# Loading block 1's weight tiles straight into the place of their low halves

## The chip, the cores and the metric

The kernel runs on one core of a Trainium2 chip. The metric is the time of one execution in microseconds (us). Three runs of the kernel before gave 1268.77 to 1269.28 us, median 1268.92 us.

## The reference, cut to what matters

The whole computation is two blocks over x of 128 samples, 32 steps and 512 channels, in fp32. Each block adds to x what a conditioning layer and a feed-forward layer make of it. The change lies in block 1, whose feed-forward layer is a gated one with 1792 hidden units and rank-4 scales on each weight:

```python
def _L1_cond_ref(x, adapter_ids, base_weight, base_bias, lora_A_w, lora_B_w):
    result = jnp.einsum('bsd,od->bso', x, base_weight) + base_bias
    h = jnp.einsum('bsd,brd->bsr', x, lora_A_w[adapter_ids])
    return result + jnp.einsum('bsr,bor->bso', h, lora_B_w[adapter_ids])

def _anemll_linear(x, w, su, sv):
    return jnp.einsum('bsh,oh->bso', x, w * (su @ sv))

a = _anemll_linear(x, gate_w, gate_su, gate_sv)
b = _anemll_linear(x, up_w, up_su, up_sv)
out = _anemll_linear(jax.nn.silu(a) * b, down_w, down_su, down_sv)
```

## The kernel before, in words

Every fp32 operand of a matmul is split in two: a rounded high half, which ScalarE writes (`high`, line 656), and the rest as a low half, which VectorE subtracts (`low`, line 899). `split3` (line 1347) then multiplies high by high, high by low and low by high, so one product of a 128x512 weight tile is 12 matmuls of 512 columns. Everything below is about block 1, which starts near 290 us.

Block 0 has scaled the gate, up and down weights and stored them in DRAM. Block 1 takes the samples in four groups (g = 0 to 3). A group has three stages on TensorE:

- The unit stage makes z, the output of the conditioning layer, and from it fourteen blocks of combinations, seven products' worth, each split in high and low (`z_high`, `z_low`; the semaphore `z_split` counts them to 14).
- Seven pairs (p = 0 to 6) of hidden chunks. Gate and up of a pair are computed by a Strassen-like scheme with seven products (j = 0 to 6), one weight tile each. Products 0 to 3 write the four PSUM pairs BA, BD, BB, BC; products 4 to 6 accumulate into BA, BC and BD after ScalarE and VectorE have taken the first values out. ScalarE copies BA to s1 (line 848); VectorE makes u2 = s1 + BB (line 1282), u3 = u2 + BC (line 1289), and u3 + BD (line 1291, semaphore `c22_made`), then the SiLU factors are multiplied.
- The down stage: 28 tiles (a = 0 to 27), 14 for each half of the tokens, with the hidden activations split three tiles ahead (`act_high`, `act_low`, three buffers `act_r`).

So a group uses 77 weight tiles, 11 rounds of seven; tile q of the whole run lies in slot q mod 7. Before the change a round is loaded into `raw`, seven tiles of 256 KB, in two transfers of four and three tiles (`load_round`, line 506, on the queue of SyncE). ScalarE's `w_high(q)` (line 766) waits for the transfer and for TensorE to have used tile q - 7, and writes the high half into `w_r[:, j, 0]`; VectorE's `w_low(q)` (line 1187) writes the low half into `w_r[:, j, 1]` from `raw`. TensorE waits for `w_split` before each tile.

The order on each engine is written out by hand, and an engine does nothing out of order. ScalarE's `pair` (line 841) waits for product 0 and for all 14 parts of z, copies s1, splits tiles q+6 to q+9, and so on (q is the first tile of the pair); VectorE's `pair` (line 1272) has its `w_low` calls between the sums. In the down stage iteration a splits activation tile a+3, then weight tile a+6 (lines 872 and 1312). In group 0 alone tiles 0 to 5 are split within the unit stage. SyncE's queue is one list too: in the down stage it waits for the hidden tiles to be complete (`mul_done`), loads the residual of the first half (`load_res`), the next group's x (`load_xt`), further rounds, waits for the output of the first half, stores it (`store_out`), loads the second residual once the store has landed, and goes on.

Of the kernel before, what the change touches and what calls it, by code (L numbers as in the profile page):

```python
# [6 lines left out]
F32 = mybir.dt.float32  # L7
# [7 lines left out]
P = 128  # L15
BATCH, SEQ, DIM = 128, 32, 512
# [15 lines left out]
NG = BATCH // GS  # L32
# [6 lines left out]
PAIRS, PRODS = CH // 2, 7  # L39
TILES = PAIRS * PRODS + 2 * CH  # L40
ROUNDS = TILES // PRODS

LA, LC = 16, 32
PH_S, PH_C, PH_Q, NPH = 0, LA + 2, 2 * LA + 2, 2 * LA + 2 + LC
# [29 lines left out]
def wait(eng, sem, value):  # L74
    if value > 0:
        eng.wait_ge(sem, value)


def build(nc, t):
    ctx = ExitStack()  # L80
    with ctx:
        def sem(name):
            return ctx.enter_context(nc.semaphore(name))

        def place(name, shape, dt, offset):

            with ExitStack() as st:
                if offset:
                    st.enter_context(nc.sbuf_tensor(f"below_{name}", [P, offset // 4], F32))
                return st.enter_context(nc.sbuf_tensor(name, shape, dt))  # L90
# [80 lines left out]
        z_r = [place(f"z_r{n}", [P, PRODS, 2, 2, TOK], F32R, o) for n, o in ((0, 57344), (1, 0))]  # L171
        a_first = place("a_first", [P, UNITS, 8, KD * RANK1], F32, 8192)
        proj_raw = place("proj_raw", [P, KD, DIM], F32, 73728)
        raw = place("raw", [P, PRODS, DIM], F32, 114688)
        w_r = place("w_r", [P, PRODS, 2, DIM], F32R, 129024)
        act_r = [place(f"act_r{n}", [P, 2, TOK], F32R, 157696 + 4096 * n) for n in range(3)]
        t2 = place("t2", [P, 2, TOK], F32, 157696)
# [115 lines left out]
        zc_made = sem("z_combination_made")  # L293
        z_hi = sem("z_block_high")
        z_split = sem("z_block_split")
        w_in = [sem(f"weight_tiles{n}_in") for n in range(2)]
        w_hi = sem("weight_tile_high")
        w_split = sem("weight_tile_split")
        prod_done = sem("product_done")
# [74 lines left out]
        def _(sp):  # L374
# [131 lines left out]
            def load_round(g, r):  # L506

                n = ROUNDS * g + r
                for part, (j0, j1) in enumerate(((0, 4), (4, 7))):
                    wait(sp, w_split, PRODS * n if part else PRODS * (n - 1) + 4)  # L510
                    if r < PAIRS:
                        sp.dma_start(raw[:, j0:j1].rearrange("p j n -> p j n"),
                                     ws_d[r, :, j0:j1].rearrange("p j m n -> p j (m n)")).then_inc(w_in[part], 16)
                    else:
                        c = (r - PAIRS) % 2 * PRODS
                        sp.dma_start(raw[:, j0:j1], wd_d[c + j0:c + j1].rearrange("c p n -> p c n")
                                     ).then_inc(w_in[part], 16)

            def load_res(g, half):
# [13 lines left out]
            for g in range(NG):  # L533
                if g == 0:
                    load_round(0, 0)
                for r in range(1, PAIRS):
                    load_round(g, r)
                load_round(g, PAIRS)
                load_round(g, PAIRS + 1)
                sp.wait_ge(mul_done, 4 * PAIRS * (g + 1))  # L540
                load_res(g, 0)
                if g + 1 < NG:
                    load_xt(g + 1, 0)
                load_round(g, PAIRS + 2)
                if g + 1 < NG:
                    load_xt(g + 1, 1)
                load_round(g, PAIRS + 3)
                store_out(g, 0)
                load_res(g, 1)
                if g + 1 < NG:  # L550
                    load_round(g + 1, 0)
                store_out(g, 1)
# [101 lines left out]
        def _(act):  # L654
            def high(out, in_):
                return act.activation(out, in_, ACT.Copy)  # L656
# [109 lines left out]
            def w_high(q):  # L766

                n, j = divmod(q, PRODS)
                act.wait_ge(w_in[j >= 4], 16 * (n + 1))
                wait_tile_used(act, q - PRODS)  # L770
                high(w_r[:, j, 0], raw[:, j]).then_inc(w_hi, 1)

            def bg_high(g, u):
                act.wait_ge(b_in[b_home(g, u)], 16 * b_count(g, u))
# [29 lines left out]
            def unit_stage(g):  # L804
                if g == 0:
                    bg_high(0, 0)
                    bg_high(0, 1)
                hm_high(g, 0)
                hm_high(g, 1)
                for o in range(KD):  # L810
                    z_copy(g, 0, o)
                    z_high(g, o)
                for u in (2, 3):
                    hm_high(g, u)
                    bg_high(g, u)
                if g == 0:
                    for q in range(3):
                        w_high(q)
                z_copy(g, 1, 0)
                z_high(g, 4)  # L820
                z_copy(g, 1, 1)
                z_high(g, 5)
                if g == 0:
                    for q in range(3, PRODS - 1):
                        w_high(q)
                z_copy(g, 1, 2)
                z_copy(g, 1, 3)
                for n in range(6, len(ZORD)):
                    z_high(g, n)
# [11 lines left out]
            def pair(g, p):  # L841
                n = PAIRS * g + p
                q = TILES * g + PRODS * p
                last = p == PAIRS - 1
                act.wait_ge(prod_done, 14 * n + 2)
                act.wait_ge(z_split, 14 * (g + 1))
                wait(act, mul_done, 4 * n - 1)
                act.activation(s1[:], BA[:], ACT.Copy).then_inc(s1_made, 1)  # L848
                w_high(q + 6)
                w_high(q + 7)  # L850
                w_high(q + 8)
                w_high(q + 9)
                if last:
                    act_high(g, 0)
                act.wait_ge(c22_made, n + 1)
                act.activation(u3[:, 0], u3[:, 0], ACT.Silu).then_inc(silu_done, 1)
                act.wait_ge(prod_done, 14 * n + 9)
                wait(act, mul_done, 4 * n - 3)
                act.activation(g11[:], BA[:, 0], ACT.Silu).then_inc(silu_done, 1)
                w_high(q + 10)  # L860
                w_high(q + 11)
                act.wait_ge(c21_made, n + 1)
                act.activation(s1[:, 0], s1[:, 0], ACT.Silu).then_inc(silu_done, 1)
                if last:
                    act_high(g, 1)
                w_high(q + 12)
                act.wait_ge(c12_made, n + 1)
                act.activation(u2[:, 0], u2[:, 0], ACT.Silu).then_inc(silu_done, 1)
                if last:
                    act_high(g, 2)  # L870

            def down(g):
                for a in range(2 * CH):
                    q = TILES * g + PAIRS * PRODS + a
                    if a + 3 < 2 * CH:
                        act_high(g, a + 3)
                    if q + 6 < TILES * NG:
                        w_high(q + 6)
                    if g + 1 < NG:
                        if 4 <= a < 8:  # L880
                            xt_high(g + 1, 0, a - 4)
                        if 14 <= a < 18:
                            xt_high(g + 1, 1, a - 14)
                        if a in (10, 15, 20, 24):
                            at_high(g + 1, (10, 15, 20, 24).index(a))
                        if a in (12, 18):
                            bg_high(g + 1, (12, 18).index(a))
# [8 lines left out]
        def _(dve):  # L896
# [290 lines left out]
            def w_low(q):  # L1187
                j = q % PRODS
                dve.wait_ge(w_hi, q + 1)
                low(w_r[:, j, 1], raw[:, j], w_r[:, j, 0]).then_inc(w_split, 1)  # L1190

            def mask_h(g, u):
                dve.wait_ge(h_done, UNITS * g + u + 1)
# [23 lines left out]
            def unit_stage(g):  # L1217
# [18 lines left out]
                for k in range(2):  # L1236
                    dve.wait_ge(z_made, 8 * g + 4 + k + 1)
                    dve.tensor_tensor(z32[:, 0, k], z32[:, 1, k], z32[:, 0, k], ALU.subtract).then_inc(zc_made, 1)
                    z_low(g, 4 + k)
                if g == 0:  # L1240
                    for q in range(3, PRODS - 1):
                        w_low(q)
                for k in range(2):
                    dve.wait_ge(z_made, 8 * g + 6 + k + 1)
                    dve.wait_ge(zc_made, 8 * g + 1 + k)
# [26 lines left out]
            def pair(g, p):  # L1272
                n = PAIRS * g + p
                q = TILES * g + PRODS * p
                last = p == PAIRS - 1
                if p:
                    w_low(q + 6)
                    w_low(q + 7)
                dve.wait_ge(prod_done, 14 * n + 6)
                dve.wait_ge(s1_made, n + 1)  # L1280
                wait(dve, mul_done, 4 * n)
                dve.tensor_tensor(u2[:], s1[:], BB[:], ALU.add).then_inc(u2_made, 1)  # L1282
                if p:
                    w_low(q + 8)
                if last:
                    act_low(g, 0)
                dve.wait_ge(prod_done, 14 * n + 8)
# [1 line left out]
                dve.tensor_tensor(u3[:], u2[:], BC[:], ALU.add).then_inc(u3_made, 1)  # L1289
                dve.wait_ge(u3_made, n + 1)  # L1290
                dve.tensor_tensor(u3[:], u3[:], BD[:], ALU.add).then_inc(c22_made, 1)
                for i in range(9 if p else 6, 10):
                    w_low(q + i)
                dve.wait_ge(prod_done, 14 * n + 10)
                multiply(g, p, 0, 2, g11[:], BA[:, 1])
                w_low(q + 10)
                multiply(g, p, 1, 1, u3[:, 0], u3[:, 1])
                dve.wait_ge(prod_done, 14 * n + 12)
                dve.tensor_tensor(s1[:], u2[:], BC[:], ALU.add).then_inc(c21_made, 1)
                w_low(q + 11)  # L1300
                if last:
                    act_low(g, 1)
                dve.wait_ge(prod_done, 14 * n + 14)
                dve.wait_ge(c21_made, n + 1)
                dve.tensor_tensor(u2[:], u2[:], BD[:], ALU.add).then_inc(c12_made, 1)  # L1305
                multiply(g, p, 2, 3, s1[:, 0], s1[:, 1])
                w_low(q + 12)
                multiply(g, p, 3, 4, u2[:, 0], u2[:, 1])
                if last:
                    act_low(g, 2)  # L1310
# [1 line left out]
            def down(g):  # L1312
                for a in range(2 * CH):
                    q = TILES * g + PAIRS * PRODS + a
                    if a + 3 < 2 * CH:
                        act_low(g, a + 3)
                    if q + 6 < TILES * NG:
                        w_low(q + 6)
                    if a in (14, 15):
                        for o in range(2):  # L1320
                            evacuate(g, 0, 2 * (a - 14) + o)
# [353 lines left out]
```

## Time and profile before

| | us |
|---|---|
| median of three runs | 1268.92 |
| the profiled execution, its own time | 1270.88 |
| the profiled execution, its span (first to last instruction) | 1269.1 |
| TensorE matmuls busy | 1215.3 (96%) |
| VectorE busy | 827.4 (65%) |
| ScalarE busy | 500.0 (39%) |

The rows are those of this one profiled execution. Times in them are from the start of its span. PEld is TensorE's weight load, which runs ahead of and beside the matmuls (PE); a run of 12 equal loads is one product, or half of one tile in the down stage is 6. An idle time in square brackets stands before a row with what ended it. PEclk is the clock granted to TensorE as a share of 2.4 GHz.

### The profile page before, as it was taken

The numbers are of one execution on the slowest core, as the hardware profiler recorded it, in microseconds if no ns is written. First come the engines' busy times: TensorE is split into PE (matmuls) and PEld (weight loads), VectorE is DVE, ScalarE is ACT, GpSimd is POOL, SyncE is SP. The second block draws the span as 40 slices with busy tenths as digits, with TensorE's granted clock in tenths as the row PEclk, the third lists the DMA queues.
The fourth block names the chain that finished last, engine by engine and source line by source line (L and its number), as shares of the span: only waits on it lengthen the run. The fifth ranks groups of instructions, "written<-read, shape, count | busy, mean of one in ns | idle before, by whom it ended". The sixth has DMA issues, their size and how long they took to land.

```text
span 1269.1 us, 15715 instructions
## 1 busy us (share of the span) xinstructions
PE 1215.3 (96%) x5832; PEld 1021.3 (80%) x5832; DVE 827.4 (65%) x1310; ACT 500.0 (39%) x876; POOL 215.5 (17%) x221
## 2 busy tenths in 40 slices
PE   0889999999999999999999999999999999999998
PEld 0678888888788888888888888888888888888886
DVE  8676766764866767638676674677675637667653
ACT  1322222333633445445334553543345535334442
POOL 5044237101200003520000053200001610000000
PEclk9789999999999999999999999999999999999999
DMA  8667877863323245422322553033226521232432
GB/s 289 201 197 238 255 243 248 261 224 108 108 88 113 91 154 178 141 75 93 116 92 83 190 208 117 17 126 104 85 96 211 187 79 59 89 110 92 121 136 75
DMA packets 99342, 180.87 MB, mean 143 GB/s; under 512 B 9282, under 2 KB 59586, under 8 KB 93507
## 3 DMA queue, kind: packets, MB, share of 16 engines
q1 hardware_dynamic: 93890, 171.47, 41.3%
q0 software_dynamic: 5376, 8.40, 2.1%
q8 instruction: 47, 0.77, 0.2%
q14 instruction: 29, 0.23, 0.1%
HBM read 146.39 MB, written 33.46 MB: 142 GB/s over the span
## 4 chain that ended last, share of the span: by engine, by line
PE 87%; DVE 8%; DMA 3%; issue 1%; ACT 1%; SPq 0%; DVEq 0%; ACTq 0%
PE bank_a L1347 20%; PE bank_c L1347 20%; PE bank_d L1347 20%; PE bank_b L1347 14%; PE ps_base L1347 6%; PE ps_conv L1347 3%; DMA xa<-in_x_t 2%; PE ps_ag L1389 1%; DMA raw<-gate_up_scratch 1%; DVE ph_t L949 1%; DVE z_r L899 1%; PE ps_scale L1427 1%; DVE x1t L1059 0%; PE ps_ag L1391 0%; PE ps_scale L1347 0%
## 5 line engine op out<-in xcount | busy, mean ns | idle before, releaser
L899 DVE TENSOR_TENSOR w_r<-raw,w_r 128x512 fp32r<-128x512 f32 x308 | 207.6, 687 | 28.7 <-ACT w_r L656 28.7
L656 ACT ACTIVATE w_r<-raw 128x512 fp32r<-128x512 f32 x308 | 184.2, 621 | 79.9 <-PE bank_b L1347 50.4
L615 POOL DMA_INDIRECT low_raw<-in_lora_a,ia_u x96 | 100.6, 1048 | 602.0 <-DVE at_r L899 506.7
L1347 PE MATMUL bank_a<-z_r,w_r 128*128 128x512 f32 x672 | 161.6, 390 | 1.2 <-ACT s L848 1.2
L1347 PE MATMUL bank_d<-z_r,w_r 128*128 128x512 f32 x672 | 161.9, 390 | 0.6 <-DVE u L1305 0.5
L1347 PE MATMUL bank_c<-z_r,w_r 128*128 128x512 f32 x672 | 161.4, 389 | 0.0
L1347 PEld LDWEIGHTS bank_d<-z_r,w_r 128*128 128x128 f32 x672 | 125.9, 188 | 28.1 <-issue 2.1
L1347 PEld LDWEIGHTS bank_a<-z_r,w_r 128*128 128x128 f32 x672 | 125.9, 188 | 27.5 <-issue 1.6
L1347 PEld LDWEIGHTS bank_c<-z_r,w_r 128*128 128x128 f32 x672 | 126.2, 188 | 26.2
L899 DVE TENSOR_TENSOR act_r<-act,act_r 128x512 fp32r<-128x512 f32 x112 | 77.0, 691 | 87.9 <-ACT act_r L656 87.6
L656 ACT ACTIVATE act_r<-act 128x512 fp32r<-128x512 f32 x112 | 69.9, 628 | 107.3 <-PE bank_b L1347 66.4
L1347 PE MATMUL ps_base<-yt_r,base_r 128*128 128x512 f32 x360 | 88.7, 395 | 2.7 <-DVE x1t L1059 2.7
L1347 PE MATMUL bank_b<-act_r,w_r 128*128 128x512 f32 x336 | 85.3, 389 | 0.0
L1347 PE MATMUL bank_d<-act_r,w_r 128*128 128x512 f32 x336 | 85.3, 389 | 0.0
L1347 PE MATMUL bank_a<-act_r,w_r 128*128 128x512 f32 x336 | 85.3, 389 | 0.0
L1347 PE MATMUL bank_c<-act_r,w_r 128*128 128x512 f32 x336 | 85.3, 389 | 0.0
L1347 PE MATMUL bank_b<-z_r,w_r 128*128 128x512 f32 x336 | 80.7, 389 | 0.0
L1347 PEld LDWEIGHTS ps_base<-yt_r,base_r 128*128 128x128 f32 x360 | 65.9, 188 | 17.0 <-DVE x1t L1059 3.5
L1282 DVE TENSOR_TENSOR u<-s,bank_b 128x1024 f32<-128x1024 f32 x28 | 34.2, 1221 | 65.4 <-PE bank_b L1347 60.6
L1347 PEld LDWEIGHTS bank_a<-act_r,w_r 128*128 128x128 f32 x336 | 63.1, 188 | 13.1
L1347 PEld LDWEIGHTS bank_c<-act_r,w_r 128*128 128x128 f32 x336 | 63.1, 188 | 13.1
L1347 PEld LDWEIGHTS bank_b<-z_r,w_r 128*128 128x128 f32 x336 | 63.1, 188 | 13.1
(227 smaller groups left out, 1716.6 us busy)
## 6 DMA issues: line engine op xcount, KB each, us to landing
raw<-gate_up_scratch SPq DMA_DIRECT2D x28, 1024.0 KB, 5.2
raw<-gate_up_scratch SPq DMA_DIRECT2D x28, 768.0 KB, 4.4
toep<-kernel_scratch SPq DMA_DIRECT2D x32, 512.0 KB, 4.5
raw<-down_scratch SPq DMA_DIRECT2D x16, 1024.0 KB, 5.2
raw<-down_scratch SPq DMA_DIRECT2D x16, 768.0 KB, 4.7
xa<-in_x_t SPq DMA_DIRECT2D x8, 1024.0 KB, 9.6
x_scratch<-x1t SPq DMA_DIRECT2D x8, 1024.0 KB, 6.5
res<-x_scratch SPq DMA_DIRECT2D x8, 1024.0 KB, 6.5
```

The source lines that it names most:

```text
L615: pool.indirect_dma_start(dst, None, t["lora_a"], bass.IndirectOffsetOnAxis(ap=ia_u[:, sample:sample + 1], axis=0)).then_inc(a_in if g els ...
L656: return act.activation(out, in_, ACT.Copy)
L899: return dve.tensor_tensor(out, whole, high_.bitcast(F32), ALU.subtract)
L949: last = dve.tensor_scalar(T[:, :, n0:n1], T[:, :, n0:n1], off, MAGIC, ALU.add, ALU.add)
L1282: dve.tensor_tensor(u2[:], s1[:], BB[:], ALU.add).then_inc(u2_made, 1)
L1347: last = pe.matmul(out, wk[a], xk[b], start=start and n == 0, stop=stop and n == total - 1, skip_group_check=more)
L1389: pe.matmul(ps_ag[:, 0:2 * AGW], yt_r[b % 2][:, 0, k, j], ag_r[:, k].rearrange("p s n -> p (s n)"), start=k == 0, stop=False)
L1427: last = pe.matmul(sc[kh][:, 2 * P * kk:2 * P * (kk + 1)], scales_r[:, k0:k0 + P], scales_r[:, 2 * P * pr:2 * P * (pr + 1)], start=True, s ...
```

## The change

- `raw` is given up. `load_round` writes a tile where its low half will stand (`w_r[:, j, 1]`), in four transfers a round (tiles 0-1, 2-3, 4-5, 6) instead of two. Each waits until TensorE has used the last of the tiles that it overwrites, with `wait_tile_used`, where before it waited for `w_split`.
- `w_high` reads the loaded tile there and no longer waits for TensorE itself; `w_low` subtracts in place.
- Tiles are split three ahead of TensorE where it was six. In group 0's unit stage only tiles 0 to 2 are split; in a pair the calls run from q+3 to q+9 where they ran from q+6 to q+12; in the down stage iteration a splits tile a+3.
- In SyncE's list the second, third and fourth round of the down stage each stand later: the second behind the residual and x loads, the fourth behind the store of the first half and the second residual.

```diff
+W_PARTS = ((0, 2), (2, 4), (4, 6), (6, 7))
-        raw = place("raw", [P, PRODS, DIM], F32, 114688)
-                for part, (j0, j1) in enumerate(((0, 4), (4, 7))):
-                    wait(sp, w_split, PRODS * n if part else PRODS * (n - 1) + 4)
+                for part, (j0, j1) in enumerate(W_PARTS):
+                    wait_tile_used(sp, PRODS * (n - 1) + j1 - 1)
-                        sp.dma_start(raw[:, j0:j1].rearrange("p j n -> p j n"),
+                        sp.dma_start(w_r[:, j0:j1, 1].bitcast(F32),
                                      ws_d[r, :, j0:j1]...
                 load_round(g, PAIRS)
-                load_round(g, PAIRS + 1)
                 sp.wait_ge(mul_done, 4 * PAIRS * (g + 1))
                 load_res(g, 0)
                 if g + 1 < NG:
                     load_xt(g + 1, 0)
-                load_round(g, PAIRS + 2)
+                load_round(g, PAIRS + 1)
                 if g + 1 < NG:
                     load_xt(g + 1, 1)
-                load_round(g, PAIRS + 3)
+                load_round(g, PAIRS + 2)
                 store_out(g, 0)
                 load_res(g, 1)
+                load_round(g, PAIRS + 3)
...
# ScalarE
-                act.wait_ge(w_in[j >= 4], 16 * (n + 1))
-                wait_tile_used(act, q - PRODS)
-                high(w_r[:, j, 0], raw[:, j]).then_inc(w_hi, 1)
+                act.wait_ge(w_in[[j < j1 for _, j1 in W_PARTS].index(True)], 16 * (n + 1))
+                high(w_r[:, j, 0], w_r[:, j, 1].bitcast(F32)).then_inc(w_hi, 1)
...
-                if g == 0:
-                    for q in range(3, PRODS - 1):
-                        w_high(q)
...
                 wait(act, mul_done, 4 * n - 1)
                 act.activation(s1[:], BA[:], ACT.Copy).then_inc(s1_made, 1)
+                w_high(q + 3)
+                w_high(q + 4)
+                w_high(q + 5)
                 w_high(q + 6)
-                w_high(q + 7)
-                w_high(q + 8)
-                w_high(q + 9)
...
# VectorE
-                low(w_r[:, j, 1], raw[:, j], w_r[:, j, 0]).then_inc(w_split, 1)
+                low(w_r[:, j, 1], w_r[:, j, 1].bitcast(F32), w_r[:, j, 0]).then_inc(w_split, 1)
...
+                w_low(q + 3)
                 if p:
-                    w_low(q + 6)
-                    w_low(q + 7)
+                    w_low(q + 4)
                 dve.wait_ge(prod_done, 14 * n + 6)
...
                 if p:
-                    w_low(q + 8)
+                    w_low(q + 5)
...
                 dve.tensor_tensor(u3[:], u3[:], BD[:], ALU.add).then_inc(c22_made, 1)
-                for i in range(9 if p else 6, 10):
+                for i in range(6 if p else 4, 7):
                     w_low(q + i)
```

## Rows read from the trace of the kernel before

**Rows 1.** The page, part 1: busy time, share of the span and instructions.

```profile
PE 1215.3 (96%) x5832; PEld 1021.3 (80%) x5832; DVE 827.4 (65%) x1310; ACT 500.0 (39%) x876; POOL 215.5 (17%) x221
```

**Rows 2.** The page, part 4: the chain that ended last, by engine.

```profile
PE 87%; DVE 8%; DMA 3%; issue 1%; ACT 1%; SPq 0%; DVEq 0%; ACTq 0%
```

**Rows 3.** The waits: engine, for whom, us in total, times, longest.

```profile
PEld bank_a L1347 <- issue: 2.9, 2, 1.6
...
PEld bank_d L1347 <- issue: 2.1, 4, 0.7
```

**Rows 4.** Timeline of TensorE's weight loads, z products: start us, us, what.

```profile
322.60 2.60 PEld L1347 LDWEIGHTS bank_a<-z_r,w_r 128*128 128x128 f32 x12
...
567.48 2.60 PEld L1347 LDWEIGHTS bank_a<-z_r,w_r 128*128 128x128 f32 x12
...
575.57 2.68 PEld L1347 LDWEIGHTS bank_c<-z_r,w_r 128*128 128x128 f32 x12
...
597.54 2.46 PEld L1347 LDWEIGHTS bank_a<-z_r,w_r 128*128 128x128 f32 x11
```

**Rows 5.** Timeline of ScalarE, first pair of group 1.

```profile
573.84 2.27 ACT L656 ACTIVATE z_r<-z 128x512 fp32r<-128x512 f32 x4 [1.36 <-DVE z L1255]
...
577.09 1.03 ACT L848 ACTIVATE s<-bank_a 128x1024 f32<-128x1024 f32 x1 [0.97 <-issue]
578.01 2.18 ACT L656 ACTIVATE w_r<-raw 128x512 fp32r<-128x512 f32 x4
```

**Rows 6.** Timeline of VectorE, first pairs of groups 0 and 1.

```profile
331.25 2.50 DVE L899 TENSOR_TENSOR z_r<-z,z_r 128x512 fp32r<-128x512 f32 x4
...
574.51 2.50 DVE L899 TENSOR_TENSOR z_r<-z,z_r 128x512 fp32r<-128x512 f32 x4
...
579.53 1.22 DVE L1289 TENSOR_TENSOR u<-u,bank_c 128x1024 f32<-128x1024 f32 x1
580.78 1.22 DVE L1291 TENSOR_TENSOR u<-u,bank_d 128x1024 f32<-128x1024 f32 x1
581.92 2.49 DVE L899 TENSOR_TENSOR w_r<-raw,w_r 128x512 fp32r<-128x512 f32 x4
...
597.96 1.22 DVE L1289 TENSOR_TENSOR u<-u,bank_c 128x1024 f32<-128x1024 f32 x1 [0.90 <-PE bank_c L1347]
```

**Rows 7.** Timeline of SyncE's queue, down stage of group 0: start of issue, us.

```profile
463.97 0.49 SPq L521 DMA_DIRECT2D res<-x_scratch  x1
...
509.53 0.36 SPq L521 DMA_DIRECT2D res<-x_scratch  x1
```

**Rows 8.** DMA issues from 463.9 to 464.7 us: size, us from issue to landing.

```profile
res<-x_scratch SPq DMA_DIRECT2D x1, 1024.0 KB, 8.6
xt<-x_scratch SPq DMA_DIRECT2D x1, 1024.0 KB, 10.9
raw<-down_scratch SPq DMA_DIRECT2D x1, 768.0 KB, 5.0
```

**Rows 9.** DMA issues from 509 to 510 us.

```profile
res<-x_scratch SPq DMA_DIRECT2D x1, 1024.0 KB, 5.7
```

**Rows 10.** The page, part 6: median us to landing of two kinds of load.

```profile
toep<-kernel_scratch SPq DMA_DIRECT2D x32, 512.0 KB, 4.5
raw<-down_scratch SPq DMA_DIRECT2D x16, 1024.0 KB, 5.2
```

**Rows 11.** Timelines of the down stage, group 0: ScalarE's split, TensorE's tile 21.

```profile
472.43 0.62 ACT L656 ACTIVATE w_r<-raw 128x512 fp32r<-128x512 f32 x1
...
514.99 1.32 PEld L1347 LDWEIGHTS bank_c<-act_r,w_r 128*128 128x128 f32 x6
```

**Rows 12.** Windows: length, busy us (count) of each engine, PEclk, DMA share, GB/s.

```profile
57.91:60.03 2.12, 0.00 (x0) 0.00 (x0) 1.37 (x4) 1.41 (x2) 0.00 (x0) 0.96 0.73 278
60.03:70.00 9.97, 7.28 (x27) 6.74 (x28) 4.49 (x8) 2.86 (x5) 3.21 (x4) 0.50 0.62 245
...
209.46:211.50 2.04, 0.00 (x0) 0.00 (x0) 1.89 (x3) 0.68 (x3) 1.43 (x3) 1.00 1.01 290
```

More of the change, by code:

```diff
@@ L295, in build @@
         z_split = sem("z_block_split")
-        w_in = [sem(f"weight_tiles{n}_in") for n in range(2)]
+        w_in = [sem(f"weight_tiles{n}_in") for n in range(len(W_PARTS))]
         w_hi = sem("weight_tile_high")
@@ L515, in load_round @@
                         c = (r - PAIRS) % 2 * PRODS
-                        sp.dma_start(raw[:, j0:j1], wd_d[c + j0:c + j1].rearrange("c p n -> p c n")
+                        sp.dma_start(w_r[:, j0:j1, 1].bitcast(F32), wd_d[c + j0:c + j1].rearrange("c p n -> p c n")
                                      ).then_inc(w_in[part], 16)
@@ L859, in pair @@
                 act.activation(g11[:], BA[:, 0], ACT.Silu).then_inc(silu_done, 1)
-                w_high(q + 10)
-                w_high(q + 11)
+                w_high(q + 7)
+                w_high(q + 8)
                 act.wait_ge(c21_made, n + 1)
@@ L865, in pair @@
                     act_high(g, 1)
-                w_high(q + 12)
+                w_high(q + 9)
                 act.wait_ge(c12_made, n + 1)
@@ L876, in down @@
                         act_high(g, a + 3)
-                    if q + 6 < TILES * NG:
-                        w_high(q + 6)
+                    if q + 3 < TILES * NG:
+                        w_high(q + 3)
                     if g + 1 < NG:
@@ L1239, in unit_stage @@
                     z_low(g, 4 + k)
-                if g == 0:
-                    for q in range(3, PRODS - 1):
-                        w_low(q)
                 for k in range(2):
@@ L1295, in pair @@
                 multiply(g, p, 0, 2, g11[:], BA[:, 1])
-                w_low(q + 10)
+                w_low(q + 7)
                 multiply(g, p, 1, 1, u3[:, 0], u3[:, 1])
@@ L1299, in pair @@
                 dve.tensor_tensor(s1[:], u2[:], BC[:], ALU.add).then_inc(c21_made, 1)
-                w_low(q + 11)
+                w_low(q + 8)
                 if last:
@@ L1306, in pair @@
                 multiply(g, p, 2, 3, s1[:, 0], s1[:, 1])
-                w_low(q + 12)
+                w_low(q + 9)
                 multiply(g, p, 3, 4, u2[:, 0], u2[:, 1])
@@ L1316, in down @@
                         act_low(g, a + 3)
-                    if q + 6 < TILES * NG:
-                        w_low(q + 6)
+                    if q + 3 < TILES * NG:
+                        w_low(q + 3)
                     if a in (14, 15):
```

## The prediction, made before the changed kernel was run

> **What bounds the kernel now.** I read the page's busy times first: TensorE's matmuls fill 96% of the span [rows 1]. The chain that ended last says the same, 87% on TensorE and 8% on VectorE [rows 2]. So an edit can gain only what TensorE idles, and costs what it makes TensorE wait. The list of waits shows how little idles in block 1: weight loads for BA wait once for 1.6 us (group 0, product 4) and those for BD four times, 2.1 us in all (product 1 of the second pair in each group), 3.7 us together [rows 3]. I then followed the first pair of a group instruction by instruction on the three engines [rows 4 to 6], and the queue of SyncE in the down stage [rows 7 to 10]. A product's weight loads start every 2.72 us (575.57 is three products behind 567.48, whose own start was 0.07 late) [rows 4]; I call these starts slots.
>
> **The waits that go.** The four late products 1 come from ScalarE being held by a `raw` load; round 1 can now be loaded as soon as TensorE has used tiles 0 and 1. In group 0 the six extra instructions for tiles 3 to 5 leave the z chain: the last four z subtractions start 8.65 us after product 0 (331.25 less 322.60) against 7.03 us in group 1 (574.51 less 567.48) [rows 4, 6], so product 4's wait of 1.6 us goes too. A late group of loads makes up about 0.1 us of its delay, so I count 3.7 less 0.5: a gain of 3.2 us.
>
> **First new wait: product 3 of the first pair, four times.** Until now tiles 3 to 6 of a group had been split before, in the down stage or the unit stage. Now only tiles 0 to 2 are ready. `w_high(q+3)` stands on ScalarE behind the wait for all 14 parts of z and behind the copy of s1. In group 1 VectorE ends the z parts at 577.01 (574.51 + 2.50) [rows 6], the copy starts at 577.09 and the first split behind it at 578.01 [rows 5]. VectorE's part starts 0.67 us after ScalarE's (573.84 and 574.51) and takes 0.69 (four of them 2.49 at 0.60 apart) [rows 5, 6]: tile 3 is ready at 578.01 + 0.67 + 0.69 = 579.37, and with 0.03 for the semaphore product 3 starts at 579.40 where its slot is 575.57 [rows 4]. That is 3.83 us, nothing beside it: TensorE's next instruction is this product. With group 0's z chain now like the others', four times: 15.3 us.
>
> **Second new wait: product 4 of the first pair, four times.** In the first pair VectorE's `w_low(q+4)` stands behind u3 and c22, and u3 needs product 3. Product 3 ends one slot later, 582.12. u3 starts 0.42 us behind the next slot (597.96 against 597.54) [rows 4, 6], here 582.54; the sum with BD starts 1.25 later (579.53, 580.78) and the first `w_low` 1.14 after that (581.92) [rows 6]: 584.93, ready at 585.62, product 4 at 585.65 against a slot of 582.12. 3.53 us, four times: 14.1 us. The two waits are in series, since the second begins with the end of product 3. After it the sums lie ahead of products 5 and 6 (u3 and c22 done before 584.9), so these wait for nothing.
>
> **Pairs 1 to 6.** With T the slot of product 0: the split of q+3 ends near T+5.2 and that of q+4 at T+5.8, for slots T+8.2 and T+10.9; q+5 follows u2 near T+10.3 for T+13.6; q+6 follows c22 near T+14.2 for T+16.3. VectorE and ScalarE issue as many instructions as before in the same places. The last transfer of a round can start at T+0.2 and ScalarE wants it at about T+5.4; 512 KB took 4.5 us [rows 10], and if it took three more, tile 6 would still be in time. Cost 0; a part that lands later than that would cost its lateness in each of 44 rounds, the cover being two slots. Twice as many issues (0.4 to 0.5 us each [rows 7]) lie on SyncE, which otherwise waits. Runs of 2 KB instead of 8 KB: the down tiles already came in 2 KB runs, 1 MB in 5.2 us [rows 10], in time for every split; cost 0, with the spare time above as its cover.
>
> **The down stage, second round.** Its first part (tiles 7, 8) now stands behind the residual and x, 2 MB. Before, 768 KB, residual and x issued within 0.6 us landed after 5.0, 8.6 and 10.9 us [rows 8], 2.75 MB by 475.4. Now 2.5 MB start some 2 us sooner, since the wait for the last hidden tile no longer stands behind that 768 KB, so they land by about 472.6. ScalarE comes to it at 472.43 [rows 11]; slot 7 is 514.99 less 14 slots, 476.9 [rows 11], and 1.4 us are needed after landing. Spare 2.9 us, cost 0; a landing 5 us later would cost 2 us, in three groups.
>
> **Third new wait: tile 21, four times.** The first part of the last round now stands behind the store of the first half and the second residual, which is issued at 509.53 [rows 7] because it waits for the store to land. The part is issued at 509.9. Alone it would land at 514.4 (4.5 us) [rows 10]; behind the residual, which lands at 515.23 [rows 9], it takes half of what 1 MB adds in a queue (2.3 to 3.6 us between landings) [rows 8], so 516.6. These are the ends: ready at 515.8 or 518.0 with 0.67 + 0.69 us of splitting, against slot 514.99 [rows 11]: 0.8 to 3.0, and 5.0 if the parts behind it land together with it. I take 3.0, since the rows show landings in the order of issue: 12.0 us in four groups. The Trainium skill ("DMA: Bandwidth & Descriptors", Queues, rings and completion order) says that descriptors are taken in ring order but that a later one may finish its write earlier; by the second half of that the low end would hold, 3.2 us for the four.
>
> **TensorE's clock.** These would be the longest gaps since the start. After an idle of 2.12 us at 57.91 the granted clock fell to 0.50, 1.2 GHz, for 9.97 us in which TensorE worked 7.28 us; after an idle of 2.04 us at 209.46 it stayed at 1.00 [rows 12]. What one fall costs is half the work done in it: 3.6 us by that row, 0 if it doesn't fall. The new gaps of 3.8 and 3.5 us are nearer to the one that fell, and longer; they lie one product apart and share a low stretch in part (product 3 and what follows product 4). I take 4.0 us for each first pair and 1.5 for tile 21, whose gap is shorter: 22 us in four groups, ends 0 and 4 x 3 x 3.6 = 43. The Trainium skill ("TensorE: Matmul & The Clock Gate", Why this matters for your kernels) tells to leave no long idle gap between bursts, as the clock goes back to its lower rate; by it the two gaps of the first pair fall and tile 21's need not.
>
> **The sum.** -3.2 + 15.3 + 14.1 + 12.0 + 22 = +60.2 us on the span of 1269.1 us, 1329.3. The profiled execution's own time was 1270.88, the median of the runs 1268.92; on the median the same difference gives 1329.
>
> **Rivals.** (1) The three waits come, the clock stays at 2.4 GHz: +38.2, 1307 us. For it: the gap of 2.04 us. Against: the one of 2.12 us, and the new ones are longer. (2) The part for tile 21 isn't held by the residual: waits of 0.8 instead of 3.0 and no fall of the clock there, 60.2 - 8.8 - 6 = +45, 1314 us. (3) Three tiles of lead are too short in every round, because loads of 512 KB beside each other land late: another 0.5 us in 44 rounds, +22, 1351 us. The row of 4.5 us speaks against. (4) Not slower: ScalarE is no longer held by `raw` in the second pair and group 0's z chain is shorter, while tile 3's split is done by 575.57: -3.2, 1265.7 us. It decides at one point, the place of `w_high(q+3)` behind the wait for z and the s1 copy; the copy's row at 577.09 is already 1.5 us behind the slot. That the edit doesn't do what it says would be the same case.
>
> **How the numbers follow.** Forecast 0.60, (1) 0.16, (2) 0.12, (3) 0.09, (4) 0.03. The range 1305 to 1341 holds the forecast with its clock term between one half and one and a half times, (2) and (1), and leaves (3), (4) and the far ends out. Faster by over 0.2% 0.01, within 0.2% (about 2.5 us, what can be told from no change) 0.01, slower 0.98: only (4) is not slower, and even it is split with the chance that a part of the new waits remains.
>
> **What would show it.** In the changed kernel's trace: in each group a gap in the weight loads before product 3 of the first pair, ended by VectorE's w_r, of 3.8 us, and a second before product 4 of 3.5 us; product 1 of the second pair on time; a gap of about 3 us before down tile 21, ended by the split behind a load of `w_r` that ScalarE waits for; granted clock 0.50 behind the gaps of the first pair. The prediction is wrong if product 3 starts before the s1 copy, if tile 21 is on time, or if the clock stays at 1.00.

## The result, and the profile after

The changed kernel takes 1328.35 us (median of four, 1325.76 to 1329.81) against 1269.10 us, a ratio of 1.0461 with a 95% interval of 1.0440 to 1.0482: slower by 59.3 us. The forecast was 1329. The profiled execution after is the fastest of the four, 1325.76 us, with a span of 1324.0 us, 54.9 us over the span before.

The page of the changed kernel, part 1:

```profile
PE 1234.0 (93%) x5832; PEld 1031.6 (78%) x5832; DVE 828.3 (63%) x1310; ACT 496.5 (37%) x876; POOL 220.0 (17%) x221
```

Its waits, the two of TensorE on a split weight tile of block 1 (engine, for whom, us in total, times, longest):

```profile
PE bank_c L1341 <- DVE w_r L896: 23.8, 8, 3.5
PE bank_a L1341 <- DVE w_r L896: 12.7, 4, 3.2
```

TensorE's share fell from 96% [rows 1] to 93%, VectorE and ScalarE do the same work, and there are twelve waits for a split weight tile where there was none: eight before a tile that goes to BC (product 3 and down tile 21 of four groups), four before one that goes to BA (product 4). Of the waits of [rows 3], the 3.7 us among the products are gone; the row for BA also holds 1.3 us at the start of block 1's first unit stage (288 us), and that wait stays.

The weight loads of the first pair of group 0 and the two gaps of group 1, in the changed kernel (start us, us, what, idle before and what ended it):

```profile
321.99 2.60 PEld L1341 LDWEIGHTS bank_a<-z_r,w_r 128*128 128x128 f32 x12
324.63 2.68 PEld L1341 LDWEIGHTS bank_d<-z_r,w_r 128*128 128x128 f32 x12
327.36 2.68 PEld L1341 LDWEIGHTS bank_b<-z_r,w_r 128*128 128x128 f32 x12
333.93 2.63 PEld L1341 LDWEIGHTS bank_c<-z_r,w_r 128*128 128x128 f32 x12 [3.89 <-DVE w_r L896]
340.16 4.77 PEld L1341 LDWEIGHTS bank_a<-z_r,w_r 128*128 128x128 f32 x12 [3.60 <-DVE w_r L896]
345.02 3.21 PEld L1341 LDWEIGHTS bank_c<-z_r,w_r 128*128 128x128 f32 x12
...
589.62 4.77 PEld L1341 LDWEIGHTS bank_c<-z_r,w_r 128*128 128x128 f32 x12 [3.88 <-DVE w_r L896]
598.28 4.18 PEld L1341 LDWEIGHTS bank_a<-z_r,w_r 128*128 128x128 f32 x12 [3.89 <-DVE w_r L896]
```

Products 0 to 2 run at 2.72 us each as in [rows 4]. The loads stand idle for 3.89 us before product 3 and 3.60 before product 4; by their starts the two are 3.85 and 3.51 us late. The second cost stands in the lengths: 12 loads take 2.6 to 2.7 us at 2.4 GHz, and 4.77 at 1.2 GHz. In group 0 the clock was still high after the first gap (2.63) and low after the second; in group 1 it was low after both. The windows of group 0's products 3 and 4 give the granted clock itself (the columns are those of [rows 12]), 1.00 and then 0.50:

```profile
333.93:336.60 2.67, 2.67 (x12) 2.17 (x12) 1.08 (x1) 2.06 (x3) 0.00 (x0) 1.00 0.00 0
340.16:345.00 4.84, 4.84 (x11) 3.80 (x12) 1.15 (x2) 1.64 (x4) 0.00 (x0) 0.50 0.00 2
```

What VectorE did meanwhile, same kernel, group 0:

```profile
333.18 0.69 DVE L896 TENSOR_TENSOR w_r<-w_r 128x512 fp32r<-128x512 f32 x1 [1.67 <-ACT w_r L657]
333.79 1.22 DVE L1276 TENSOR_TENSOR u<-s,bank_b 128x1024 f32<-128x1024 f32 x1
337.02 1.22 DVE L1283 TENSOR_TENSOR u<-u,bank_c 128x1024 f32<-128x1024 f32 x1 [2.02 <-PE bank_c L1341]
338.28 1.22 DVE L1285 TENSOR_TENSOR u<-u,bank_d 128x1024 f32<-128x1024 f32 x1
339.42 1.89 DVE L896 TENSOR_TENSOR w_r<-w_r 128x512 fp32r<-128x512 f32 x3
```

Tile 3's low half is done at 333.87 and product 3 starts at 333.93. VectorE then has 2.02 us with nothing to do, with tile 4's high half ready, because the next calls in its list are the two sums that need product 3; tile 4's low half starts at 339.42, behind them. Product 3's own wait is ScalarE's order, its next two rows:

```profile
331.61 1.02 ACT L845 ACTIVATE s<-bank_a 128x1024 f32<-128x1024 f32 x1 [0.98 <-DVE z_r L896]
332.53 2.18 ACT L657 ACTIVATE w_r<-w_r 128x512 fp32r<-128x512 f32 x4
```

The copy of s1 waits for the last part of z, and the split of tile 3 for the copy, as in [rows 5].

The down stage of group 0 in the changed kernel. SyncE's issues:

```profile
512.95 0.35 SPq L527 DMA_DIRECT2D out_x<-res  x1
516.88 0.37 SPq L522 DMA_DIRECT2D res<-x_scratch  x1
517.30 5.80 SPq L517 DMA_DIRECT2D w_r<-down_scratch  x4
```

The transfers of these issues (number, size, us from issue to landing):

```profile
res<-x_scratch SPq DMA_DIRECT2D x1, 1024.0 KB, 5.5
w_r<-down_scratch SPq DMA_DIRECT2D x1, 512.0 KB, 6.6
```

ScalarE, at the high half of tile 21:

```profile
523.88 0.63 ACT L657 ACTIVATE w_r<-w_r 128x512 fp32r<-128x512 f32 x1 [5.91 <-DMA w_r<-down_scratch]
```

TensorE's weight loads, at tile 21:

```profile
525.29 1.22 PEld L1341 LDWEIGHTS bank_c<-act_r,w_r 128*128 128x128 f32 x6 [2.97 <-DVE w_r L896]
```

The part is issued at 517.30 and lands at 523.9, 6.6 us later, where the median of such a part is 3.9 us; the residual issued 0.4 us ahead lands at 522.4. ScalarE, which wants tile 21 at 518, is held 5.91 us, and TensorE 2.97.

The lengths of the stages, from the first weight load of one to the first of the next (us, groups 0 to 3; before, after, and the kernel e8 of the next section), show that nothing else moved in block 1:

| stage | before | after | e8 |
|---|---|---|---|
| seven pairs | 135.3, 133.4, 133.6, 133.7 | 143.3, 144.5, 144.3, 144.9 | 133.2 four times |
| down, groups 0 to 2 | 76.2 three times | 79.0, 80.8, 80.8 | 76.2, 76.4, 76.2 |
| down of group 3 to the end | 81.7 | 84.1 | 81.7 |
| unit stage, groups 1 to 3 | 33.5 three times | 33.5 three times | 33.5 three times |

### The profile page after: what moved, and what is told of

Its sections match the earlier page's. It is cut to its first block, busy times and chain, and to the rows that moved or that the text cites. A ratio compares the mean times of both kernels' runs of the same rounds, so it can differ in the third digit from the quotient of the medians.

```text
span 1324.0 us, 15502 instructions
## 1 busy us (share of the span) xinstructions
PE 1234.0 (93%) x5832; PEld 1031.6 (78%) x5832; DVE 828.3 (63%) x1310; ACT 496.5 (37%) x876; POOL 220.0 (17%) x221
## 4 chain that ended last, share of the span: by engine, by line
PE 85%; DVE 9%; DMA 3%; ACT 2%; issue 1%; SPq 0%; DVEq 0%; ACTq 0%
PE bank_a L1341 20%; PE bank_c L1341 20%; PE bank_d L1341 18%; PE bank_b L1341 13%; PE ps_base L1341 7%; PE ps_conv L1341 4%; DMA w_r<-down_scratch 2%; PE ps_ag L1383 1%; DVE z_r L896 1%; DMA xa<-in_x_t 1%; ACT z_r L657 1%; DVE w_r L896 1%; DVE ph_t L946 1%; PE ps_ag L1385 0%; DVE t L1240 0%
## 5 line engine op out<-in xcount | busy, mean ns | idle before, releaser
L896 DVE TENSOR_TENSOR w_r<-w_r 128x512 fp32r<-128x512 f32 x308 | 207.9, 686 | 60.7 <-ACT w_r L657 60.6
L616 POOL DMA_INDIRECT low_raw<-in_lora_a,ia_u x96 | 105.2, 1096 | 635.7 <-DVE at_r L896 536.0
L657 ACT ACTIVATE w_r<-w_r 128x512 fp32r<-128x512 f32 x308 | 178.5, 619 | 24.3 <-DMA w_r<-down_scratch 24.3
L1341 PE MATMUL bank_a<-z_r,w_r 128*128 128x512 f32 x672 | 171.1, 406 | 12.7 <-DVE w_r L896 12.7
L1341 PE MATMUL bank_c<-z_r,w_r 128*128 128x512 f32 x672 | 168.3, 401 | 13.8 <-DVE w_r L896 13.8
L1341 PEld LDWEIGHTS bank_a<-z_r,w_r 128*128 128x128 f32 x672 | 131.6, 197 | 42.5 <-DVE w_r L896 14.7
L1341 PEld LDWEIGHTS bank_c<-z_r,w_r 128*128 128x128 f32 x672 | 130.7, 195 | 43.5 <-DVE w_r L896 15.5
L853 ACT ACTIVATE u<-u 128x512 f32<-128x512 f32 x28 | 17.7, 633 | 202.8 <-DVE u L1285 202.8
L896 DVE TENSOR_TENSOR z_r<-z,z_r 128x512 fp32r<-128x512 f32 x48 | 31.8, 690 | 69.8 <-ACT z_r L657 69.0
L1341 PEld LDWEIGHTS bank_d<-act_r,w_r 128*128 128x128 f32 x336 | 64.5, 192 | 13.8
```

Of the source, the lines that this page charges most:

```text
L616: pool.indirect_dma_start(dst, None, t["lora_a"], bass.IndirectOffsetOnAxis(ap=ia_u[:, sample:sample + 1], axis=0)).then_inc(a_in if g els ...
L896: return dve.tensor_tensor(out, whole, high_.bitcast(F32), ALU.subtract)
L1341: last = pe.matmul(out, wk[a], xk[b], start=start and n == 0, stop=stop and n == total - 1, skip_group_check=more)
```

## The experiments

Each ratio is to the kernel before, run on the same chip in the same set of runs.

**e1: the first pair's tiles split in the unit stage.** In the idle time between the first four z parts, for all groups:

```diff
                 for o in range(KD):
                     z_copy(g, 0, o)
                     z_high(g, o)
+                    for i in EARLY[g == 0].get(o, ()):   # {1: (3, 4), 2: (5, 6)}; group 0: {1: (0, 1, 2), 2: (3, 4, 5)}
+                        w_high(TILES * g + i)
...
-                w_high(q + 3)
-                w_high(q + 4)
-                w_high(q + 5)
-                w_high(q + 6)
+                if p:
+                    for i in range(3, 7):
+                        w_high(q + i)
```

(and the same for `w_low`; tile 6 of group 0 stands a little later.)

> Tiles 3 to 6 of each group are split in the unit stage, in ScalarE's and VectorE's idle time between the z parts, so nothing is split before the fourth product of the first pair; all else is the changed kernel. Theory (order of the splits makes the first two new waits): both gaps of each first pair go, 15.3 + 14.1 us, and the falls of the clock behind them; what is left over the kernel before is the wait for tile 21, 12 us and a few us of clock, less 3.2: 1278 to 1284 us. Rival (the transfers into the low halves, in 2 KB runs and four parts, are what costs): product 3 still waits, then for its load, and the time stays above 1310 us.

Measured: 1285.43 us, ratio 1.0118 (1.0095 to 1.0140), 1.4 us above the theory's range; the kernel before was 1.3 us above its earlier median in this set (1270.39). Both gaps are gone from all four groups, the pairs take 133.2 us each. What remains lies before tile 21, 3.1, 3.4, 3.1 and 3.4 us, and the clock fell behind three of the four. The loads into the low halves cost the pairs nothing.

**e2: the last round ahead of the store again.**

```diff
                 load_round(g, PAIRS + 2)
+                load_round(g, PAIRS + 3)
                 store_out(g, 0)
                 load_res(g, 1)
-                load_round(g, PAIRS + 3)
```

> In SyncE's list the fourth round of the down stage stands ahead of the store of the first half and the second residual again; all else is the changed kernel. Theory: the wait before tile 21 goes, 3.0 us in four groups and the clock's falls behind two of them (3 to 4 us): 1311 to 1315 us; the store of the first half moves some 10 us later and nobody waits for it. Rival (the part is late by itself, as a load of 512 KB beside others): tile 21 still waits 1 us or more, and the time stays above 1320 us.

Measured: 1314.34 us, ratio 1.0351 (1.0326 to 1.0375). Tile 21 is on time and the total is where the theory had it, but "nobody waits for it" was wrong: a new gap stands before down tile 24, 0.8, 2.2 and 2.0 us in groups 0 to 2.

**e3: both edits.**

> Both edits: tiles 3 to 6 split in the unit stage, and the fourth round ahead of the store. Theory: all three waits and all falls of the clock go and the gain of 3.2 us is left: 1265.9 us, 0.25% under the kernel before, PEclk 0.99. Rival (three tiles of lead or the four short transfers cost something in every round): above 1269 us, with small gaps before products of the later pairs.

Measured: 1271.53 us, ratio 1.0012 (1.0001 to 1.0022). The theory's time didn't come. The rival's did, but not its cause: the pairs take 133.2 us in every group, without a gap. What eats the gain is again tile 24, by 1.0, 2.2 and 1.0 us. SyncE's queue in group 1 of e3, the store and the second residual:

```profile
759.05 0.43 SPq L528 DMA_DIRECT2D out_x<-res  x1
764.34 0.37 SPq L523 DMA_DIRECT2D res<-x_scratch  x1
```

ScalarE there:

```profile
759.21 0.62 ACT L658 ACTIVATE w_r<-w_r 128x512 fp32r<-128x512 f32 x1
765.95 0.63 ACT L658 ACTIVATE at_r<-low_raw 128x512 fp32r<-128x512 f32 x1 [6.12 <-DMA low_raw<-in_lora_a,ia_u]
```

And TensorE:

```profile
768.56 1.24 PEld L1343 LDWEIGHTS bank_c<-act_r,w_r 128*128 128x128 f32 x6 [2.19 <-DVE w_r L897]
```

ScalarE is held 6.12 us by the gather of the next group's third adapter (indirect loads that GpSimd issues), where it was 3.84 us before the change:

```profile
763.43 0.63 ACT L656 ACTIVATE at_r<-low_raw 128x512 fp32r<-128x512 f32 x1 [3.84 <-DMA low_raw<-in_lora_a,ia_u]
```

The gather's last issue, before the change and in e3:

```profile
760.04 1.17 POOL L615 DMA_INDIRECT low_raw<-in_lora_a,ia_u  x1 [0.30 <-issue]
```

```profile
761.16 0.94 POOL L617 DMA_INDIRECT low_raw<-in_lora_a,ia_u  x1 [0.30 <-issue]
```

Before, the store went out at 748.62, ahead of this gather; here at 759.05, beside its last issues. From the last issue to ScalarE's split it is 4.79 us in e3 and 3.39 before; so 1.4 of the 2.3 us come from a gather that lands later, and the other 0.9 from ScalarE, which reaches this call earlier relative to the last issue. The last part of the round, 256 KB, was issued at 758.67, right ahead of the store. e8 and e9 test this account; e8 moves that part as well as the store.

**e4: tile 4's low half beside tile 3's.**

```diff
                 w_low(q + 3)
-                if p:
-                    w_low(q + 4)
+                w_low(q + 4)
...
-                for i in range(6 if p else 4, 7):
+                for i in range(6 if p else 5, 7):
```

> One call moved on VectorE: the low half of the first pair's fifth tile stands beside the fourth's at the head of the pair, ahead of the three sums; all else is the changed kernel. Theory (the second wait is a split queued behind the sums): the gap before product 4 goes, 3.5 us in four groups, and with it the falls behind it, about 2 us each: 1304 to 1308 us, the gap before product 3 stays at 3.9 us. Rival (product 4 waits for the same things as product 3, its ScalarE half or the s1 copy): the gap moves or stays, above 1320 us.

Measured: 1310.54 us, ratio 1.0312 (1.0292 to 1.0331). The gap before product 3 stays, the one before product 4 is gone, and a smaller one comes before product 5, whose low half still stands behind the sums: 0.8, 0.8, 0.5 and 0.6 us in the four groups. These 2.7 us are about what the time lies above the theory's range (2.5 us). Weight loads, group 0 of e4:

```profile
334.56 4.77 PEld L1340 LDWEIGHTS bank_c<-z_r,w_r 128*128 128x128 f32 x12 [3.89 <-DVE w_r L896]
339.43 3.00 PEld L1340 LDWEIGHTS bank_a<-z_r,w_r 128*128 128x128 f32 x12
343.22 2.60 PEld L1340 LDWEIGHTS bank_c<-z_r,w_r 128*128 128x128 f32 x12 [0.80 <-DVE w_r L896]
```

One moved call is worth 17.1 us of the four groups' pairs (577.0 us in the changed kernel, 559.9 here); the ratio went from 1.0461 to 1.0312, 1.5%.

**e6: TensorE kept busy in the gaps.** The extra matmuls are no part of the computation.

```diff
+                    if p == 0 and j == 3:
+                        pe.wait_ge(z_made, 8 * g + 8)
+                        filler(BC[:, 0], 15)
+                    if p == 0 and j == 4:
+                        pe.wait_ge(u2_made, n + 1)
+                        filler(BB[:, 0], 13)
                     pe.wait_ge(w_split, TILES * g + PRODS * p + j + 1)
...
+                    if a == 21:
+                        pe.wait_ge(out_made, 8 * g + 4)
+                        for _ in range(11):
+                            pe.matmul(BA[:, 0], proj_r[:, 0, 0, 0:P], proj_r[:, 0, 0], start=True, stop=True)
```

> The changed kernel with matmuls of 512 columns put into its three gaps, 15 before product 3 and 13 before product 4 of each first pair, 11 before down tile 21, into PSUM that is free there; each set is shorter than its gap, so the waits stay and TensorE isn't idle in them. Theory (the clock costs a share of its own, 17 to 18 us by the excess lengths of the products behind the gaps in the changed kernel's trace): 1310 to 1312 us, PEclk 1.00 from 330 us on. Rival (the waits alone make the whole loss, the lower clock stands beside idle time and costs nothing): 1326 us or more.

Measured: 1308.19 us, ratio 1.0297 (1.0281 to 1.0312), 1.6% under the changed kernel and 1.8 us below the theory's range. Weight loads, group 0 of e6:

```profile
331.73 3.36 PEld L1520 LDWEIGHTS bank_c<-proj_r 128*128 128x128 f32 x15
335.59 2.60 PEld L1341 LDWEIGHTS bank_c<-z_r,w_r 128*128 128x128 f32 x12 [0.50 <-DVE w_r L896]
338.22 2.91 PEld L1520 LDWEIGHTS bank_b<-proj_r 128*128 128x128 f32 x13
341.78 2.59 PEld L1341 LDWEIGHTS bank_a<-z_r,w_r 128*128 128x128 f32 x12 [0.65 <-DVE w_r L896]
```

Products 3 and 4 start 3.86 and 3.47 us late, as in the changed kernel (3.85 and 3.51), for the same splits; the loads of each take 2.6 us. From the first product to the end, the window of the two kernels (length, busy us of TensorE, its weight loads, VectorE, ScalarE and GpSimd, PEclk, DMA share, GB/s), the changed kernel first:

```profile
322.00:1324.00 1002.00, 960.29 (x4275) 794.23 (x4273) 612.91 (x854) 404.57 (x694) 112.12 (x103) 0.98 0.35 109
```

```profile
323.60:1307.80 984.20, 977.22 (x4431) 810.83 (x4429) 612.37 (x854) 403.96 (x694) 111.75 (x103) 1.00 0.34 111
```

The clock alone was worth 17.8 us in these two executions. The waits, less the gain, make the rest: 984.2 against 946.5 us before (322.6 to 1269.1) is 37.7 us, for a forecast of 38.2.

**e8: only the first part of the last round ahead of the store.**

```diff
-                store_out(g, 0)
-                load_res(g, 1)
-                load_round(g, PAIRS + 3)
+                load_round(g, PAIRS + 3, (0,))
+                store_out(g, 0)
+                load_res(g, 1)
+                load_round(g, PAIRS + 3, range(1, len(W_PARTS)))
```

(on e1's splits)

> As the kernel with both edits, but only the first part of the down stage's fourth round (tiles 21, 22) stands ahead of the store of the first half; parts two to four stand behind the second residual, as in the changed kernel. Theory (with the whole round ahead, the store came 10 us later, among the gathers of the next group's adapters, and ScalarE, held by them, split down tile 24 late: 1.0, 2.2 and 1.0 us in three groups): the store is issued where it was before the change, no gap is left in the down stage, and the time is 3 us under the kernel before, ratio 0.9975. Rival (the short gaps come from the three-tile lead itself, whatever the store does): gaps of 1 to 2 us before tile 24 stay, ratio 1.000 to 1.001.

Measured: 1268.26 us, ratio 0.9984 (0.9974 to 0.9993): faster than the kernel before by 0.16%, less than the 0.25% of the theory, which the interval holds. One gap is left in the down stages, 0.36 us in group 1; the gather holds ScalarE 3.69 us there instead of 6.12, so the rival falls. The round's last part doesn't explain it: issued at 755.30, it lands at 759.2, 1.4 us after the gather's last issue (757.78), and ScalarE's split comes 3.0 us after that issue; in e3 the part lands 0.5 us after it (761.7 and 761.16), and the split comes 4.8 us after it. The store is what no longer runs beside it. The window of e8 from the first product on:

```profile
321.70:1265.30 943.60, 938.49 (x4275) 781.85 (x4273) 610.13 (x850) 402.23 (x690) 111.13 (x103) 1.00 0.36 115
```

That is 2.9 us under 946.5. So e8 gets nearly all of the 3.2 us that the change has to give, without `raw`. The medians differ by less, 1.8 us, and the interval (0.9 to 3.3 us) holds both. Times also differ ahead of the first product, which starts at 321.7 to 324.9 us in these traces, one of each kernel; whether the splits moved into group 0's unit stage cost something there isn't shown.

**e9: e3 with the third adapter split later.**

```diff
-                        if a in (10, 15, 20, 24):
-                            at_high(g + 1, (10, 15, 20, 24).index(a))
+                        if a in (10, 15, 22, 24):
+                            at_high(g + 1, (10, 15, 22, 24).index(a))
```

> As the kernel with both edits, but ScalarE and VectorE split the third adapter tile of the next group in iteration 22 of the down stage, not 20; the gathers and the store are as there. Theory (ScalarE is held in iteration 20 by the gather, and tile 24 stands behind it): the gap before tile 24 goes, about 4 us less than the kernel with both edits, ratio 0.997 to 0.999 to the kernel before; a small wait may come back later, since the fourth adapter's gather starts later. Rival (tile 24 waits for its load): the gap stays.

Measured: 1270.09 us, ratio 1.0003 (0.9993 to 1.0013), above the theory's 0.997 to 0.999. The gap before tile 24 is gone (down stages of 76.2 us), with the gathers and the store as in e3: the adapter's split held ScalarE, and the rival falls. Half of it came back, where the expectation had allowed for a small wait: the fourth adapter comes later, and the unit stages of groups 1 to 3 take 33.8, 34.8 and 34.1 us.

**e10 and e11: two parts a round.** e8 with `W_PARTS = ((0, 4), (4, 7))`, and that with e9's edit.

> As the kernel with the first part ahead of the store, but a round is loaded in two parts of four and three tiles, as before the change. Theory (two slots of cover in the pairs): the first part can start two tiles later, ScalarE waits for it about 1.7 us a round and TensorE doesn't, except in the down stage's second round, whose part stands behind residual and x: 0 to 1 us in three groups; ratio to the kernel before 0.997 to 1.000. Rival (loads are the limit once raw is gone, and four parts are needed): 0.5 us or more in each of 44 rounds, ratio above 1.015.

Measured: 1286.48 us, ratio 1.0118 (1.0101 to 1.0134). Neither: no product of a pair waits (133.2 us again), though ScalarE is held 35.2 us in 30 places there by its loads, so the cover in the pairs is as reckoned and the rival falls. The loss is in the down stage, above all before tile 24 (3.3, 4.2 and 3.5 us, with the clock behind two of them):

```profile
524.57 0.63 ACT L660 ACTIVATE at_r<-low_raw 128x512 fp32r<-128x512 f32 x1 [6.90 <-DMA low_raw<-in_lora_a,ia_u]
```

I had looked at the wait for each part and not at what a longer part, the store and the residual do to the gather.

> The kernel with two parts a round and the first part ahead of the store, but with the third adapter tile split in iteration 22 of the down stage. Theory (in the two-part kernel ScalarE was held in iteration 20 by the third adapter's gather, whose last packets share the DMA engines with a residual of 1 MB and a part of 768 KB; tiles 24 on stood behind it): the gaps of 3.3, 4.2 and 3.5 us before tile 24 and the clock's falls behind them go, 12 to 16 us, and 1 to 3 us come back in the unit stage or earlier tiles: 1271 to 1276 us. Rival (the second part, 768 KB behind the residual, lands too late for tile 25): gaps of 3 us or more stay in the down stage, above 1280 us.

Measured: 1290.99 us, ratio 1.0173 (1.0156 to 1.0191), worse than e10 and far above the theory. The gaps before tile 24 are gone, as the theory has it, but a part of the rival holds too: tile 25 waits 1.5, 1.7 and 0.9 us for the second part. And the fourth adapter's gather now ends so late (it holds ScalarE 11.6 us in group 1) that the unit stages take 38.8, 38.9 and 40.3 us. In both kernels that split the third adapter later, e9 and e11, the fourth paid for it.

## Why the prediction was right, and where its steps were off

- **The gain of 3.2 us.** The 3.7 us of waits that the prediction read from [rows 3] are gone in the changed kernel, and e8, which has only the gain, is 2.9 us shorter from the first product on.
- **Product 3, 3.83 us each.** Measured by the distance of the weight loads less 2.72: 3.85, 3.84, 3.83, 3.84. e1 takes it away by splitting earlier.
- **Product 4, 3.53 us each.** 3.51 in group 0, where the clock was still high. e4 shows the cause, the place of the call behind the sums.
- **Pairs 1 to 6 and the second round of the down stage, 0.** Right: the pairs of e1 and e8 take 133.2 us, 49 tiles of 2.72, and no tile from 7 to 14 waits. Even with two parts the pairs lose nothing.
- **Tile 21, 3.0 us each.** 2.9, 3.1, 3.1 and 2.4, 11.5 us in all for 12.0. The part lands 6.6 us after its issue (6.7 forecast). The Trainium skill's remark on a later transfer that finishes first ("DMA: Bandwidth & Descriptors", Queues, rings and completion order) did not come to bear: residual and part landed in the order of issue, 522.4 and 523.9.
- **The clock, 22 us.** This is the term that was sized too high: 17.8 us. For the first pairs I took 4.0 each, and the products there are 2.7, 3.9, 3.8 and 4.3 us longer than at 2.4 GHz; for tile 21 I took 1.5 and two of four fell, 3.1 us in all for 6.0. Of the twelve gaps, nine have the lower clock behind them, so a fall cost 2.0 us on average (17.8 over nine), where the row that the term was sized from gives 3.6 [rows 12]. The rule of the Trainium skill that long idle gaps send the clock back ("TensorE: Matmul & The Clock Gate", Why this matters for your kernels) bore out in most of the first pairs' gaps, seven of eight; the one of 3.89 us in group 0 kept 2.4 GHz. Of tile 21's gaps, which by that rule need not have fallen, two did, both of 3.1 us.

The sum for the trace was +60.2 and the span grew by 54.9; the median grew by 59.3, because the profiled execution is the fastest of four that differ by 4 us, with a mean granted clock from 0.976 down to 0.972. So a part of the closeness to 1329 is luck: on the profiled execution the sum is 5 us too high, 4 of it the clock.

## What to carry to other kernels

When a buffer is given up and the lead of its users shrinks, look for the first place after a change of stage, where the lead used to be filled in another stage: there the work now stands behind that stage's last result, and a second call behind a sum that needs the product that it feeds. Every issue moved in a DMA queue moves what stands behind it; ask what each big transfer now runs beside, the indirect gathers of another engine among them. And price a gap of a few microseconds on TensorE with what the clock takes behind it: here about 41 us of waits (37.7 net of the gain) cost 17.8 us more.

## What the runs showed of the hardware

- After a gap of 3.89 us the clock stayed at 2.4 GHz once and fell three times in the same place of the program; before the change it fell with a gap of 2.12 us [rows 12]. So a gap's length alone doesn't tell.
- Keeping TensorE busy with 39 useless matmuls a group made the kernel 1.6% faster.
- With a store of 1 MB and the last 256 KB of a round issued beside the last packets of an indirect gather, the gather landed 4.8 us after its last issue, where it was 3.4 before the change, and held its user 6.1 us where it was 3.8. That they share the DMA engines is my reading; that the time goes when they are issued earlier (3.7 us in e8) is measured, and the part alone didn't hold the gather there.
